# Token-choice experts: dense products over all tokens replaced by sorted pairs in 16 tiles

**Profile.** One profiled execution on the slowest core, in us unless ns is written; L12 is line 12 of the kernel. 1 busy time (PEld: TensorE's weight loads), 2 busy tenths in 40 slices (PEclk: granted clock), 3 DMA queues, 4 the chain that ended last, 5 costly groups with the idle time before them and its releaser, 6 DMA issues. The chain is left out here.

```text
span 632.1 us, 10024 instructions; the slowest of 8 cores (626.0 to 632.1 us)
## 1 busy us (share of the span) xinstructions
PE 555.3 (88%) x3544; PEld 459.1 (73%) x3544; DVE 461.7 (73%) x1122; ACT 371.7 (59%) x560; POOL 155.7 (25%) x146
## 2 busy tenths in 40 slices
PE   4399987999857998889999987999997959999996
PEld 3298866777636998667888856888876847888884
DVE  3859857777547386869999967676873476988885
ACT  2269525777622575577787834666654318777774
POOL 4686854010042344100000865101000120000000
PEclk9989969999976799798999999999999979999999
DMA  7421201111000000145633000100100001111111
GB/s 181 123 67 39 63 2 33 26 27 36 1 0 1 1 2 2 33 103 137 130 84 111 20 0 17 35 18 22 31 2 1 1 1 52 52 59 41 33 35 34
DMA packets 27943, 26.18 MB, mean 41 GB/s; under 512 B 4095, under 2 KB 21139, under 8 KB 27894
## 3 DMA queue, kind: packets, MB, share of 16 engines
q1 hardware_dynamic: 27894, 25.54, 15.1%
HBM read 21.27 MB, written 0.59 MB: 35 GB/s over the span
## 5 line engine op out<-in xcount | busy, mean ns | idle before, releaser
L668 DVE CUSTOM_DVE_ANT_0 ec_sums<-ec_ps_s,k_within 128x256 f32<-128x256 f32 x128 | 48.3, 421 | 20.9 <-PE ec_ps_s L849 20.4
L1035 ACT ACTIVATE ec_pT<-ec_ps_t 128x512 f32<-128x512 f32 x64 | 38.2, 599 | 31.3 <-PE ec_ps_t L871 30.3
L662 DVE TENSOR_REDUCE b_mx<-b_ps_s 128x2 f32<-128x512 f32 x64 | 43.2, 687 | 18.1 <-PE b_ps_s L849 18.0
L1035 ACT ACTIVATE b_pT<-b_ps_t 128x512 f32<-128x512 f32 x64 | 37.9, 598 | 20.7 <-PE b_ps_t L862 20.0
L432 ACT ACTIVATE f_h<-f_ps_h 128x1024 f32<-128x1024 f32 x36 | 36.8, 1028 | 17.9 <-PE f_ps_h L261 17.9
L432 ACT ACTIVATE d_h<-d_ps_h 128x1024 f32<-128x1024 f32 x36 | 36.6, 1027 | 15.4 <-PE d_ps_h L261 15.4
L442 ACT ACTIVATE d_hh<-d_h 128x1024 fp32r<-128x1024 f32 x36 | 37.2, 1057 | 7.1 <-DVE d_h L487 7.0
L442 ACT ACTIVATE f_hh<-f_h 128x1024 fp32r<-128x1024 f32 x36 | 38.0, 1062 | 5.0 <-DVE f_h L487 4.8
L862 PE MATMUL b_ps_t<-b_qm,b_kz 128*128 128x256 f32 x128 | 36.0, 317 | 3.5 <-DVE b_qm L676 2.2
L496 DVE TENSOR_TENSOR f_hl<-f_h,f_hh 128x1024 fp32r<-128x1024 f32 x32 | 38.8, 1222 | 0.1
L496 DVE TENSOR_TENSOR d_hl<-d_h,d_hh 128x1024 fp32r<-128x1024 f32 x32 | 37.9, 1221 | 0.3
(11 more groups left out here) (545 smaller groups left out, 1726.8 us busy)
## 6 DMA issues: line engine op xcount, KB each, us to landing
k_rawstack<-in_L_ffn_w SPq DMA_DIRECT2D x12, 256.0 KB, 3.5
k_rawstack<-in_L_ffn_routed_up SPq DMA_DIRECT2D x8, 256.0 KB, 2.8
k_rawstack<-in_L_ffn_routed_down SPq DMA_DIRECT2D x8, 256.0 KB, 3.2
d_gates_wide<-gate_rows SPq DMA_DIRECT2D x8, 256.0 KB, 5.2
d_xT<-gate_rows SPq DMA_DIRECT2D x8, 256.0 KB, 3.7
f_gates_wide<-gate_rows SPq DMA_DIRECT2D x8, 256.0 KB, 3.5
f_xT<-gate_rows SPq DMA_DIRECT2D x8, 256.0 KB, 3.4
b_kz<-b_ks SPq DMA_DIRECT2D x28, 64.0 KB, 2.0
```

The lines of the kernel that those rows point to most:

```text
L662: ins = dve.tensor_reduce(mx[:, u, :], ps_s[:, head % 2, :, :], AX.X, ALU.max)
L668: ins = dve.tensor_tensor_reduce(sums[:, head % 2, c, :], ps_s[:, head % 2, c, :], dist["within"][:, c, :], 1.0, LOWEST, ALU.add, ALU.max, ...
L1035: act.activation(pT[:, head % (QUADS * HG), :, :], ps_t[:, head % 2, :, :], ACT.Exp, scale=SM_SCALE).then_inc(sem["probs"], 1)
```

**Starting point.**

- median of 3 runs: 634.2 us (634.19 to 635.63)
- profiled execution, span of its slowest core: 632.1 us
- TensorE (PE) busy: 555.3 us, 88%
- VectorE (DVE) busy: 461.7 us, 73%
- ScalarE (ACT) busy: 371.7 us, 59%
- GpSimd (POOL) busy: 155.7 us, 25%
- stage d: first instruction, first and last product of `up` and `down`: 255.2, 263.5 and 371.7 us
- stage f: the same: 514.3, 522.4 and 625.9 us
- distance rows on GpSimd, lines 1103 to 1119, in stage d: 19.6 us, and casts of 2.5 us behind them
- `gate_rows`, 18 transfers of the gates, from issue to landing: 3.1 / 3.6 / 7.6 us (min/median/max)
- the choice of the experts in d: 12 dependent steps on VectorE of 0.22 us, 0.26 us apart

**Task.**

```python
x = x + 0.5 * _L0_ffn_ref(_layernorm(x), ...)   # expert choice      (stage a)
x = x + _L0_attn_ref(_layernorm(x), W_qkv)      # attention          (stage b)
x = x + 0.5 * _L0_ffn_ref(_layernorm(x), ...)   # expert choice      (stage c)
x = x + 0.5 * _L1_ffn_ref(_layernorm(x), ...)   # token choice       (stage d)
x = x + _L1_attn_ref(_layernorm(x), ...)        # attention and MLP  (stages ec, em)
x = x + 0.5 * _L1_ffn_ref(_layernorm(x), ...)   # token choice       (stage f)

def _L1_ffn_ref(x, shared_up, shared_down, routed_up, routed_down, router_w):
    H, F, E_SHARED, E_ROUTED, K = (128, 512, 1, 8, 2)
    def _expert(x, w_up, w_down):
        h = jax.nn.gelu(jnp.einsum('bsh,hf->bsf', x, w_up), approximate=False)
        return jnp.einsum('bsf,fh->bsh', h, w_down)
    shared_out = _expert(x, shared_up[0], shared_down[0])
    probs = jax.nn.softmax(jnp.einsum('bsh,he->bse', x, router_w), axis=-1)
    top_k_prob, top_k_idx = jax.lax.top_k(probs, K)
    onehot = jax.nn.one_hot(top_k_idx, E_ROUTED, dtype=x.dtype)
    gates = jnp.einsum('bsk,bske->bse', top_k_prob, onehot)
    routed_out = jnp.zeros_like(x)
    for e in range(E_ROUTED):
        routed_out = routed_out + gates[..., e:e + 1] * _expert(x, routed_up[e], routed_down[e])
    return shared_out + routed_out + x
```

**Modification.** The routed experts are no longer computed for all tokens. Each token's two chosen pairs (token, expert) are counted with matrix products against a triangle, placed in an order sorted by expert, and 2,048 such places fill 16 tiles of 128. A product against one-hot matrices gives each place the number of its pair; with these as indices 16 indirect DMAs gather the normalised rows from memory. A tile can hold rows of several experts, so 23 items (tile j - e, expert e) are gone through; `experts[j]` is a register. For each item VectorE copies the expert's weights and the tile's turned rows to fixed buffers, TensorE makes 4 products up and 4 down of 128 columns in fp32, and the result is added to the tile times a mask of its rows. 16 indirect DMAs scatter the tiles back, they are reloaded in token order and added with the gates. The shared expert is computed in fp32 for all tokens in between. The distance rows on GpSimd come ahead of the gathers, and the rounding of their tables behind the scatters. The split weights and the products of three are gone from these stages.

```diff
+PLACES = 2
+SLOT_TILES = PLACES * TILES
+ITEMS = SLOT_TILES + E - 1
...
+def token_choice(nc, tag, T, S, xn_rows, y_rows, first_time, pool_early=None, pool_last=None, loads=(), loaded=None, store=None, known=0):
...
+    LAG, STAGE, CUR, EARLY = 2, 5, 3, 3
+    TURNS = [(0,), (1,), (2,), (3,), (4, 5), (6, 7), (8, 9, 10, 11), (12, 13, 14, 15)]
+    TURN_OF = {t: b for b, turned in enumerate(TURNS) for t in turned}
+    TURN_AT = {turned[0] - 1: b for b, turned in enumerate(TURNS) if turned[0]}
+    RELOADS = 4
...
+            for e in range(EARLY if first_time else 0):
+                load_routed(e)
+            for u in range(UNITS):
+                sp.wait_ge(s_xn, u + 1)
+                sp.dma_start(xn_rows[u * UT * P:(u + 1) * UT * P, :].rearrange("(t p) d -> p t d", p=P), xn[:, tiles(u), :]).then_inc(s_rows, 16)
+            for e in range(EARLY, E if first_time else 0):
+                load_routed(e)
+            for dst, src, done in loads:
+                sp.dma_start(dst, src).then_inc(done, 16)
+            sp.wait_ge(s_down, 1)
+            sp.wait_ge(s_sc, 16 * SLOT_TILES * (ran + 1))
+            for i in range(RELOADS):
+                rows = slice(piece(i).start * P * PLACES, piece(i).stop * P * PLACES)
+                sp.dma_start(yb[:, piece(i), :, :].rearrange("p t k d -> p t (k d)"), y_rows[rows, :].rearrange("(t p k) d -> p t (k d)", p=P, k=PLACES)).then_inc(s_yb[i], 16)
+            if loads:
+                sp.wait_ge(*loaded)
             if store is not None:
+                for i in range(RELOADS):
                     sp.wait_ge(s_added, i + 1)
+                    sp.dma_start(store[0][:, piece(i), :], x[:, piece(i), :]).then_inc(store[1], 16)
+                sp.wait_ge(store[1], 16 * RELOADS)
...
+            def gather(t):
+                pool.indirect_dma_start(xg[:, t, :], None, xn_rows[:, :], bass.IndirectOffsetOnAxis(source[:, t:t + 1], 0)).then_inc(s_xg[t], 16)
+            def scatter(t):
+                pool.wait_ge(s_acc, min(t + E, ITEMS))
+                pool.indirect_dma_start(y_rows[:, :], bass.IndirectOffsetOnAxis(home[:, t:t + 1], 0), ys[:, t * D:(t + 1) * D], None).then_inc(s_sc, 16)
+            if first_time:
+                pool.memset(one_by_d[:, :], 1.0 / D).then_inc(s_one, 1)
             for u in range(known, UNITS):
                 layernorm_rstd(pool, T, tmp, s_var, s_rstd, tiles(u), u - known)
+            if pool_early:
+                pool_early(pool)
+            pool.memset(ys[:, :], 0.0).then_inc(s_zero, 1)
+            pool.wait_ge(s_rows, 16 * UNITS)
+            pool.wait_ge(s_idx, 1)
+            for t in range(SLOT_TILES):
+                gather(t)
+            pool.wait_ge(s_zero, 1)
+            for t in range(SLOT_TILES):
+                scatter(t)
+            if pool_last:
+                pool_last(pool)
...
+            def shared_up(i, chunks):
+                pe.wait_ge(S["s_raw"], 32)
+                pe.wait_ge(s_xnT, i + 1)
+                for c in chunks:
+                    if i:
+                        pe.wait_ge(s_gelu, c + 1)
+                    ins = pe.matmul(ps_h[:, c, :], S["shared"][:, 0, c * P:(c + 1) * P], xnT[:, i, :], start=True, stop=True)
+                    ins.then_inc(s_up, 1)
+            def shared_down(i, t):
+                pe.wait_ge(s_gelu, (i + 1) * FC)
+                if t == 0:
+                    pe.wait_ge(s_both, 1)
+                    pe.wait_ge(s_in, 1)
+                for c in range(FC):
+                    ins = pe.matmul(ps_y[:, i, t * D:(t + 1) * D], h[i][:, c, t * P:(t + 1) * P], S["shared"][:, 1, c * D:(c + 1) * D], start=c == 0, stop=c == FC - 1)
+                if t == UT - 1:
+                    ins.then_inc(s_down, 1)
...
+            def turn_rows(b):
+                if b >= 2:
+                    pe.wait_ge(s_xgT, b - 1)
+                if b == 0:
+                    pe.wait_ge(s_base, 1)
+                if b == 1:
+                    pe.wait_ge(s_idx, 1)
+                for k, t in enumerate(TURNS[b]):
+                    pe.wait_ge(s_xg[t], 16 * (ran + 1))
+                    ins = pe.transpose(ps_g[:, b % 2, k * P:(k + 1) * P], xg[:, t, :], ident[:, :])
+                ins.then_inc(s_gT, 1)
+            def up(j):
+                pe.wait_ge(s_cur, j + 1)
+                pe.wait_ge(s_stage, j + 1)
+                if j < LAG + 1:
+                    pe.wait_ge(s_gelu, UNITS * FC)
+                else:
+                    pe.wait_ge(s_hr, j - LAG)
+                for c in range(FC):
+                    ins = pe.matmul(ps_h[:, j % (LAG + 1), c * P:(c + 1) * P], stage[j % STAGE][:, 0, c * P:(c + 1) * P], cur[j % CUR][:, :], start=True, stop=True)
+                ins.then_inc(s_hup, 1)
+            def down(j):
+                pe.wait_ge(s_hr, j + 1)
+                if j == 1:
+                    pe.wait_ge(s_sh, 1)
+                if j >= 2:
+                    pe.wait_ge(s_acc, j - 1)
+                for c in range(FC):
+                    ins = pe.matmul(ps_down[j % 2], hr[j % (LAG + 1)][:, c * P:(c + 1) * P], stage[j % STAGE][:, 1, c * D:(c + 1) * D], start=c == 0, stop=c == FC - 1)
+                ins.then_inc(s_yr, 1)
+            fill = [(i, t) for i in range(UNITS) for t in range(UT)]
...
+            if known:
+                turn_xn(0)
+                route(1)
+                shared_up(0, range(FC))
+                count_tokens()
+                turn_xn(1)
+                shared_up(1, range(FC))
+                number_slots()
+                before = 4
+            else:
+                route(1)
+                keep_warm(pe, T, ps_h[:, 0, :], 8)
+                turn_xn(0)
+                count_tokens()
+                turn_xn(1)
+                shared_up(0, range(FC))
+                shared_up(1, range(FC // 2))
+                number_slots()
+                shared_up(1, range(FC // 2, FC))
+                before = 2
+            for i, t in fill[:before]:
+                shared_down(i, t)
+            turn_rows(0)
+            for j in range(ITEMS + LAG):
+                if j in TURN_AT and j:
+                    turn_rows(TURN_AT[j])
+                if before + j < len(fill):
+                    shared_down(*fill[before + j])
+                if j < ITEMS:
+                    up(j)
+                if j == 0:
+                    turn_rows(1)
+                if j >= LAG:
+                    down(j - LAG)
...
+            def routed_gelu(j):
+                act.wait_ge(s_hup, j + 1)
+                if j >= LAG + 1:
+                    act.wait_ge(s_yr, j - LAG)
+                act.activation(hr[j % (LAG + 1)][:, :], ps_h[:, j % (LAG + 1), :], ACT.Gelu).then_inc(s_hr, 1)
...
+            def place_tokens():
+                dve.wait_ge(s_cnt, 1)
+                chain(dve.tensor_tensor(by_expert[:, :, :], ps_cnt[:, TILES, :].unsqueeze(1).to_broadcast([P, E, E]), route_[:, ROUTE["before"]].rearrange("p (e o) -> p e o", e=E), ALU.mult))
+                chain(dve.tensor_reduce(base[:, :], by_expert[:, :, :], AX.X, ALU.add))
+                dve.scalar_tensor_tensor(at[:, :, :], ps_cnt[:, 0:TILES, :], -1.0, base[:, :].unsqueeze(1).to_broadcast([P, TILES, E]), ALU.add, ALU.add).then_inc(s_base, 1)
+                dve.wait_ge(s_base, 1)
+                for place in range(PLACES):
+                    ins = dve.tensor_tensor(hot[:, place, :, :], hot[:, place, :, :], at[:, :, :], ALU.mult)
+                chain(ins)
+                chain(dve.tensor_reduce(pos[:, 0, :], hot[:, :, :, :].rearrange("p k t e -> p (k t) e"), AX.X, ALU.max))
+                dve.tensor_scalar(pos[:, 1, :], pos[:, 0, :], P - 1, None, ALU.bitwise_and)
+                chain(dve.tensor_scalar(pos[:, 2, :], pos[:, 0, :], -P, None, ALU.bitwise_and))
+                chain(dve.tensor_tensor(of_tile[:, :, :], route_[:, ROUTE["first"]].unsqueeze(1).to_broadcast([P, SLOT_TILES, SLOT_TILES]), bcast(pos[:, 2, :], SLOT_TILES), ALU.is_equal))
+                dve.tensor_tensor(number[:, :, :], of_tile[:, :, :], bcast(route_[:, ROUTE["numbers"]], SLOT_TILES), ALU.mult).then_inc(s_number, 1)
+                for place in range(PLACES):
+                    ks = slice(place * TILES, (place + 1) * TILES)
+                    dve.tensor_tensor(in_tile[:, ks, :], route_[:, ROUTE["slot"]].unsqueeze(1).to_broadcast([P, TILES, P]), bcast(pos[:, 1, ks], P), ALU.is_equal).then_inc(s_in_tile, 1)
+            def indices():
+                dve.wait_ge(s_no, 1)
+                chain(dve.tensor_copy(home[:, :], ps_no))
+                dve.tensor_scalar(source[:, :], home[:, :], 1, None, ALU.arith_shift_right).then_inc(s_idx, 1)
...
+            def stage_weights(j):
+                if first_time and j < E:
+                    dve.wait_ge(S["s_routed"][j], 32)
+                if j >= STAGE:
+                    dve.wait_ge(s_yr, j - STAGE + 1)
+                dve.tensor_copy(stage[j % STAGE][:, :, :].rearrange("p k f -> p (k f)"),
```

(69 more changed lines are left out.)

**After the run.** New time over old: 0.957, so faster.

The changed kernel takes 608.7 us (median of 4 runs), the kernel before 634.6 us beside it. The ratio is 0.957, with a 95% interval of 0.954 to 0.960.

A forecast was written before the change was run, and what follows sets the result against it. TensorE was taken to bound stages d and f; with its rounded products replaced, f takes 109 us and d 113 us, 15 us less together, plus 2 us of gain for items at TensorE's pace: 617 us, between 596 and 644 us.

The forecast's parts named there:

- That step: Stages d and f: TensorE bounds them, busy 72.0 of 73 and 66.0 of 67 us; the change removes these products.
- 222 us together: Stages d and f after the change: f 24 + 71 + 14 = 109 us, d 30 + 71 + 12 = 113 us.
- The term of an item: Item loop of d and f: 2.7 us for each of 23 items, 62 us a stage; TensorE's part 2.3 us.
- 9 us of other products: Among the items of each stage: shared products and turned rows add 9 us.
- An fp32 product of 128 columns: Items, priced by the MLP after attention: 32 products in 9.3 us, 0.29 us each; eight per item, 53 us for 23.
- the staging copy: VectorE's work per item: a 1,024-element pass at 1.22 us, within 2 to 2.5 us to pick, stage and add.
- The rival forecast of 653 us: Item loop: register-addressed VectorE passes and falling-clock gaps make items 3.5 us, 18 us more a stage; chance of slower 0.20.
- The time ahead of the first item: Choice, counting, numbering, indices and a gather lie on the path: about 24 us in f, about 30 us in d.
- The reason given for the 30 us: Stage d, before the items: 20 us of distance rows on GpSimd now come ahead of the gathers.
- The tail: Behind the last item: scatter, reload, weighted sums and store, about 14 us in f and 12 us in d.

**Why the prediction was right, and where its sum was off.**

It was forecast that removing products of a TensorE-bound stage makes the kernel faster, 617 us in 596 to 644. The kernel takes 608.7 us.

**The main cause of the measured outcome is TensorE's smaller work.** Before, each token-choice stage made 432 rounded products of 512 columns that TensorE went through in 104 to 108 us, busy 72.0 of 73 us in one stage and 66.0 of 67 in the other. Now 23 items are gone through in 47.0 to 61.6 us in the last stage, and the whole stage takes 103.0 us on the slowest core instead of 117.8. With the items' up products made twice, 20.5 us of TensorE's time more, the items of that stage took 19.3 us more; with VectorE's weight copies doubled, 15.6 us more of VectorE, they took 5 to 6 us more. So TensorE sets the pace of the items after the change; that it set the pace before is read from its busy time. That step held.

**That the total came within 9 us is in part luck.** On the slowest core the two stages were forecast at 222 us together and took 206.1: the items were priced 22 us too high, the time ahead of them 6 us too low. The other stages took 5.1 us more, which no term stood for.

**The term of an item was mis-sized.** 2.7 us an item and 9 us of other products, 71 us a stage, were forecast; 47.0 us were measured in the last stage on undisturbed cores, with the shared products and turned rows among the items included, 2.05 us an item. Two prices were too high. An fp32 product of 128 columns was taken at 0.29 us from the busy time of 32 products, which stood in eight separate groups of four, each 1.16 us from first start to last end; in the item loop the records, two to a product, follow each other every 0.112 us, 0.22 us a product. And the staging copy was priced by a pass with two inputs, 1.22 us, where the copy takes 0.68 us and stays off the path.

**Gaps came from elsewhere than forecast and took four tenths of the gain back.** On four of eight cores the items took 59.9 to 61.6 us in the last stage, since TensorE started an instruction only every 0.7 us or more while GpSimd issued the 16 gathers back to back. With the gathers spaced by the items the kernel took 589.0 us, 0.929 of the kernel before against 0.957: the back-to-back gathers cost 2.8% of 633 us, about 17 us. With 16 plain transfers of the same size in their place the items took 47.0 to 47.1 us on every core. No term of the sum stood for this; it was hidden because the over-priced item paid for it (71 us forecast, 61.5 us on the slowest core). The rival forecast of 653 us, by items of 3.5 us, named gaps with a falling clock; the clock did fall there, to 0.64 of full over 535 to 550 us, but behind the gaps: they began at 536.7 us, and the clock was still full at 539 us.

**The time ahead of the first item was under-priced.** 24 us in the last stage and 30 us in the other were forecast, 27.3 and 32.8 us measured on the slowest core. The reason given for the 30 us failed: 20 us of distance rows on GpSimd ahead of the gathers. They are there, but in stage d they took 6.1 us, from 263.3 to 269.4 us, and GpSimd then waited 11.5 us for the indices. The group that took 4.7 us before takes 0.8 us now:

```profile
L1315 POOL TENSOR_SCALAR k_eye<-k_ident,k_neg 128x128 fp32r<-128x128 f32 x2 | 0.8, 387 | 0.2
```

The time goes into the chain of router, choice, counting, places and numbers instead. In the last stage VectorE waits in it 5.9 us for the turned rows and the router's products, and 2.9 us for the counts, which stand behind the shared expert's first four up products on TensorE. These took 5.9 us, most of it at half the clock (0.50 granted from 506 to 514 us); the next four took 3.7 us at the full clock. In the other stage the first gathered tile was turned 6.7 us after the first gather was issued, against 2.8 us in the last; the weights of the following attention are loaded at that time (the DMA engines were busy 0.59 of 285 to 290 us, against 0.13 of 525 to 530 us). That these loads hold the rows back is likely, but was not tested.

**The tail was priced right.** 12 and 14 us were forecast for scatter, reload, weighted sums and store, 11.7 and 14.2 us were measured.

**What to carry to other kernels.**

Price a loop that will be bound by an engine by the start-to-start time of its records in a dense stretch, and then ask of each transfer issued beside it what it does to the engines, not only what it moves. When work is handed to GpSimd as a row of indirect transfers, tie each to the progress of its consumer; eleven waits on a semaphore that was already there were worth about 17 us here. Look at the spans of all cores before reading the slowest: here two groups some 20 us apart meant that half of the chip showed what the kernel could do.

**What the runs showed of the hardware.**

- Gathers issued back to back by GpSimd, every 1.22 us, slowed TensorE on four of the eight cores to one instruction every 0.7 us or more, beginning 11 us after the first gather on three of them and 15 us on core 5, and ending 3.5 to 5 us after the last was issued. With the up products made twice, TensorE stood still for 11.4 and 12.9 us instead on two of the four cores, behind a ScalarE that took up finished transposes 11.6 and 13.4 us after their start, against 0.4 us on a core without the slow stretch. It struck cores 4 to 7 in the changed kernel and cores 0 to 3 in both kernels of the experiments that kept such gathers. Spaced to 1.66 us on average from the sixth on, gathers did nothing of the kind in the last stage, and neither did the 16 scatters, which wait for items and start mostly 1.8 us apart. The Trainium skill, Runtime: NRT & Kernel Launch, section Instruction fetch mechanics, says that each sequencer fetches its instructions in blocks of 16 KiB, 256 instructions, through a DMA queue of its own. The trace has three instruction packets between 525 and 560 us on core 7 and four on core 0, so whole blocks that came late would be one or two gaps and not 0.7 us at every instruction. The standstill of 11.4 us, from 554.6 to 566.05 us on core 1, is one gap, but no instruction packet lies between 546 and 568 us there. What passes between the gathers and the engines' instructions, and why on half of the cores, stays open.
- GpSimd's small operations depend on what VectorE does beside them. The same 128x128 operation took 2.33 us while VectorE ran passes with two inputs from SBUF over 1,024 elements, busy 38.5 of 44 us from 330 to 374 us, and 0.39 us while it ran short steps of 64 elements; the distance rows as a whole took 19.6 us of busy time before and 4.9 us after. The Trainium skill, GPSIMD Engine Reference, section Specifications, says that the SBUF interfaces are shared with VectorE and contended for by its instructions with two SBUF inputs or in a 2-port mode. By that rule, the trace agrees.
- An fp32 copy of 1,024 elements on VectorE took 0.68 us, a pass with two inputs of the same length 1.22 us. The Trainium skill, VectorE: DVE Perf Modes, section Mode 2×_2P, says that such a copy uses both read ports and makes two results a cycle, which a pass with two tensors can't. The two durations agree.
